# Output projection: its first tile inside the last group of heads, more banks and row buffers, loads further ahead

**Trace summary.** How to read it: one execution, slowest core, us unless ns; L and a number is a source line. 1 busy time by engine, 2 the same in 40 slices (tenths; PEclk the granted TensorE clock), 3 DMA queues, 4 the chain that set the end, 5 groups by cost and what they waited for, 6 DMA issues and landing times.

```text
span 3439.4 us, 47929 instructions
## 1 busy us (share of the span) xinstructions
PE 3313.1 (96%) x17648; PEld 1371.8 (40%) x17648; DVE 2424.7 (70%) x3450; ACT 1989.6 (58%) x2949; POOL 1966.8 (57%) x690
## 2 busy tenths in 40 slices
PE   3899999999999999989999999999999999999788
PEld 2444444444444444442333333333333333333233
DVE  6676666666666666668787777877877878776144
ACT  3444444444444444433787777877877878778411
POOL 0322232323232323223999999999999999999600
PEclk8899999999999999996999999999999999999999
DMA  4122222222222222224333333332333333331277
GB/s 169 71 71 94 84 87 78 89 89 89 78 82 94 85 82 78 86 71 84 71 72 79 76 74 71 78 77 67 83 72 67 85 70 67 85 73 42 92 261 255
DMA packets 375958, 307.64 MB, mean 89 GB/s; under 512 B 300672, under 2 KB 317056, under 8 KB 365440
## 3 DMA queue, kind: packets, MB, share of 16 engines
q1 hardware_dynamic: 375744, 304.69, 31.9%
HBM read 96.99 MB, written 139.46 MB: 69 GB/s over the span
## 4 chain that ended last, share of the span: by engine, by line
PE 46%; DMA 3%; DVE 2%; issue 1%; POOL 1%; ACT 1%; SPq 0%; POOLq 0%; ACTq 0%; DVEq 0%
PE es_for_maxima_and_scores L1058 14%; PE outputs L1049 14%; PE es_for_maxima_and_scores L1037 13%; PE misc L1082 5%; DMA k_stackT<-attention_scratch 2%; DMA out<-q_stackT 2%; DVE half_maxima L973 1%; POOL probs_sum L894 1%; PE es_for_maxima_and_scores L1115 1%; DVE q_stackT L1009 0%; ACT k_stackT L932 0%; ACT probs L926 0%; DVE q_stackT L1015 0%; DMA q_stackT<-stack_scratch 0%; PE misc L1066 0%
## 5 line engine op out<-in xcount | busy, mean ns | idle before, releaser
L973 DVE TENSOR_REDUCE half_maxima<-es_for_maxima_and_scores 128x1 f32<-128x512 f32 x2048 | 1275.6, 682 | 324.4 <-PE es_for_maxima_and_scores L1058 324.3
L926 ACT ACTIVATE probs<-es_for_maxima_and_scores,scalars 128x512 f32<-128x512 f32 x2048 | 1253.6, 692 | 379.7 <-PE es_for_maxima_and_scores L1037 377.2
L894 POOL TENSOR_TENSOR probs_sum<-probs_sum,probs 128x2048 f32<-128x2048 f32 x256 | 1164.0, 4547 | 27.8
L1058 PE MATMUL es_for_maxima_and_scores<-k_stackT,q_stackT 96*128 96x512 f16 x2048 | 800.4, 392 | 12.1 <-DMA q_stackT<-stack_scratch 11.1
L1037 PE MATMUL es_for_maxima_and_scores<-q_stackT,k_stackT 98*128 98x512 f16 x2048 | 778.2, 383 | 5.9 <-ACT probs L926 4.5
L1049 PE MATMUL outputs<-probs,v_rows 128*32 128x512 f32 x4096 | 541.1, 600 | 3.1 <-ACT probs L926 0.8
L402 POOL TENSOR_TENSOR gelu_sum<-gelu_sum,gelu_out 128x1024 f32<-128x1024 f32 x96 | 254.8, 2654 | 451.5 <-ACT gelu_out L577 451.5
L1058 PEld LDWEIGHTS es_for_maxima_and_scores<-k_stackT,q_stackT 96*128 96x128 f16 x2048 | 199.7, 98 | 603.9 <-DVE half_maxima L973 447.4
L640 PE MATMUL psA<-x_hi,ternary_fcT 128*128 128x512 f16 x1024 | 389.9, 381 | 1.4 <-DVE x_lo L448 1.4
L640 PE MATMUL psA<-x_lo,ternary_fcT 128*128 128x512 f16 x1024 | 389.8, 381 | 0.0
L652 PE MATMUL psC<-ternary_projT,h_lo 128*128 128x512 f16 x1024 | 388.0, 379 | 0.0
(11 more groups left out here) (126 smaller groups left out, 3175.8 us busy)
## 6 DMA issues: line engine op xcount, KB each, us to landing
stack_scratch<-hi_hi_lo_hi_rows SPq DMA_DIRECT2D x32, 1536.0 KB, 5.1
stack_scratch<-hi_hi_lo_hi_rows SPq DMA_DIRECT2D x32, 576.0 KB, 6.0
v_scratch<-v_rows_out SPq DMA_DIRECT2D x32, 576.0 KB, 6.9
x_rows<-in_L_attn_x SPq DMA_DIRECT2D x16, 1024.0 KB, 4.8
x_plus_ffn_scratch<-x_rows SPq DMA_DIRECT2D x16, 1024.0 KB, 3.9
v_rows<-v_scratch SPq DMA_DIRECT2D x32, 512.0 KB, 4.0
inverse_denominators<-denominators_scratch SPq DMA_DIRECT2D x256, 64.0 KB, 2.0
attention_scratch<-out_normed SPq DMA_DIRECT2D x64, 256.0 KB, 2.1
```

What stands on the lines that cost most here:

```text
L894: nc.gpsimd.tensor_tensor(acc[:, hf], pr[:, 0] if j == 1 else acc[:, hf], pr[:, j], ALU.add).then_inc(added, 1)
L926: nc.scalar.activation(pr[:, w % 8, h, :], psS[:, bank(g, HG * w + h), :], ACT.Exp, scale=keep["scal"]["escale"]).then_inc(exp_done, 1)
L973: nc.vector.tensor_reduce(mx[:, slot(n, 2), h, t, kh:kh + 1], psX[:, bank(n, r), :], axis=AX.X, op=ALU.max).then_inc(max_done, 1)
L1058: nc.tensor.matmul(psX[:, bank(n, r), :], qT[0:STACK, slot(n, 4), h, t * P:(t + 1) * P], kT[0:STACK, slot(n, 4), h, kh * BANK:(kh + 1) * B ...
```

**Timings so far.**

| what | value |
|---|---|
| time, median of 3 runs | 3440.56 us (3439.92 to 3441.74) |
| the profiled execution: time, span | 3441.16 us, 3439.4 us |
| TensorE, VectorE, ScalarE, GpSimd busy | 96%, 70%, 58%, 57% |
| mean granted clock of TensorE | 0.981 |
| bytes over the main DMA queue | 304.69 MB |

**Reference program.**

```python
xn = layernorm(x)
qkv = einsum('bld,ed->ble', xn, W_qkv)            # reshaped (b, 3, H, L, D_H) without a transpose
attn = softmax(einsum('bhqd,bhkd->bhqk', Q, K) * D_H ** -0.5)
out = einsum('bhqk,bhkd->bhqd', attn, V).transpose(0, 2, 1, 3).reshape(b, L, D_IN)
result = x + einsum('bld,ed->ble', out, W_o) + ffn(xn)   # ffn: two ternary products, gelu between
```

**Change tried.** The first projection tile is computed inside the last group of heads, one matmul behind each score matmul in units 2 to 13; its two inputs are loaded in the group before, and the first two tiles are split into high and low in eight parts. The products go round six banks instead of four. The sums get ten row buffers instead of two, eight of them in the memory of the probabilities. Loads of x + ffn run four tiles ahead, loads of attention tiles three tiles ahead in program order (two buffers as before), and nothing waits for a store to land until its buffer is used again. The last group's denominators move behind the middle of tile 1, and their inversion and spreading to tiles 1 and 2.

```diff
--- before.py
+++ after.py
@@ -683,6 +683,11 @@
 QK_LOAD = {0: 0, 3: 1, 6: 2, 9: 3}
 ONES_LOAD = 12
 ROWS_AT = 14
+TILES = B * L // TT
+HIGH_AT = 0
+LOW_AT = 1
+PROJECT_AT = 2
+AHEAD = 4
 
 
 def attention_output_stage(nc, stack_dram, v_dram, ot_dram, den_dram, yx_dram, out, keep):
@@ -692,8 +697,8 @@
     v_flat = v_dram.rearrange("b t e -> b (t e)")
     v_first = (2 * H * L) * DH - (L - TT) * E3
     ot_v = ot_dram.rearrange("(b g) f p q -> b f p g q", g=HG)
-    yx_v = yx_dram.rearrange("(b f i p) d -> b f p i d", p=P, f=2, i=4)
-    out_v = out.rearrange("b (f i p) d -> b f p i d", p=P, f=2, i=4)
+    yx_v = yx_dram.rearrange("(t i p) d -> t p i d", p=P, i=4)
+    out_v = out.rearrange("b l d -> (b l) d").rearrange("(t i p) d -> t p i d", p=P, i=4)
     with ExitStack() as ctx:
         sb = lambda name, shape, dt=F32: ctx.enter_context(nc.sbuf_tensor(name, shape, dt))
         sem = lambda name: ctx.enter_context(nc.semaphore(name))
@@ -713,7 +718,7 @@
         rows = sb("maxima_rows", [HG * KT_N, 2, P], F16)
         ones = sb("unit_rows", [2, HG * L], F16)
         psXS = ctx.enter_context(nc.psum_tensor("scores_for_maxima_and_scores", [P, 6, BANK], F32))
-        psX, psS, psP = psXS[:, 0:3], psXS[:, 3:6], psXS[:, 0:4]
+        psX, psS = psXS[:, 0:3], psXS[:, 3:6]
         psO = ctx.enter_context(nc.psum_tensor("outputs", [P, BANK], F32))
         psM = ctx.enter_context(nc.psum_tensor("misc", [P, BANK], F32))
         qk_loaded = [[sem(f"qk_loaded{k}{h}") for h in range(HG)] for k in range(2)]
@@ -730,12 +735,12 @@
         ot_stored = [sem("ot_stored0"), sem("ot_stored1")]
         ot = [kT[:, f].rearrange("p h l -> p (h l)").bitcast(F32).rearrange("p (g q) -> p g q", g=HG) for f in range(2)]
         y = [qT[:, f].rearrange("p h l -> p (h l)").bitcast(F32).rearrange("p (i d) -> p i d", i=4) for f in range(2)]
+        y += [pr[:, (t - 2) % 8] for t in range(2, TILES)]
         oth = [kT[:, 2, 2 * f:2 * f + 2, :].rearrange("p a (g q) -> p (a g) q", q=BANK) for f in range(2)]
         otl = [qT[:, 2, 2 * f:2 * f + 2, :].rearrange("p a (g q) -> p (a g) q", q=BANK) for f in range(2)]
-        ps = psP
         ot_loaded = [sem("ot_loaded0"), sem("ot_loaded1")]
-        y_loaded = [sem("y_loaded0"), sem("y_loaded1")]
-        out_stored = [sem("out_stored0"), sem("out_stored1")]
+        y_loaded = [sem(f"y_loaded{k}") for k in range(AHEAD)]
+        out_stored = [sem(f"out_stored{k}") for k in range(AHEAD)]
         ot_hi, ot_lo = sem("ot_hi_ready"), sem("ot_lo_ready")
         full, summed = sem("projection_full"), sem("summed")
         block = ctx.enter_context(nc.Block())
@@ -767,6 +772,18 @@
             body(-1, range(UNITS))
             for g in range(GROUPS):
                 body(g, range(UNITS))
+
+        def product_bank(n):
+
+            return n % 3 if n < 4 else n % 6
+
+        def product_bank_free(n):
+
+            return next((k + 1 for k in range(n - 1, -1, -1) if product_bank(k) == product_bank(n)), 0)
+
+        def halves(t, i=3):
+
+            return 4 * t + i + 1 if t < 2 else t + 7
 
         def exists(g):
             return not isinstance(g, int) or 0 <= g < GROUPS
@@ -831,8 +848,26 @@
                     sp.dma_start(rden[32 * h:32 * h + 32, hf, :],
                                  den_dram[1][hf][h:h + 1, :].to_broadcast([32, BANK])).then_inc(inv_loaded, 16)
 
-            def load_out_tile(b, f):
-                sp.dma_start(ot[f], ot_v[b][f]).then_inc(ot_loaded[f], 16)
+            def load_out_tile(t):
+                if t >= 2:
+                    sp.wait_ge(ot_lo, halves(t - 2))
+                if t >= TILES - 2:
+                    sp.wait_ge(ot_stored[t % 2], 16 * GROUPS)
+                sp.dma_start(ot[t % 2], ot_v[t // 2][t % 2]).then_inc(ot_loaded[t % 2], 16)
+
+            def load_sum(t):
+                if t == 2:
+                    sp.wait_ge(pv_done, UNITS * GROUPS)
+                    sp.wait_ge(added, 2 * (POOLED - 1) * GROUPS)
+                if t == 2 + POOLED:
+                    sp.wait_ge(d_full, 2 * GROUPS)
+                if t >= 10:
+                    sp.wait_ge(out_stored[t % AHEAD], 16 * ((t - 8) // AHEAD + 1))
+                sp.dma_start(y[t], yx_v[t]).then_inc(y_loaded[t % AHEAD], 16)
+
+            def store_sum(t):
+                sp.wait_ge(summed, 4 * t + 4)
+                sp.dma_start(out_v[t], y[t]).then_inc(out_stored[t % AHEAD], 16)
 
             def store_ot(g, hf):
                 sp.wait_ge(on_ready, lin(g, 2, hf + 1))
@@ -854,34 +889,35 @@
                         collect(*due(COLLECT, g, w))
                     if due(SPREAD, g, w):
                         spread(*due(SPREAD, g, w))
+                    if g == GROUPS - 2 and w == 10:
+                        sp.wait_ge(s_full, PER_GROUP * (GROUPS - 2))
+                        for t in range(2):
+                            load_out_tile(t)
+                            load_sum(t)
 
             for h in range(HG):
                 load_qk(0, h)
             sp.wait_ge(ones_set, 1)
             load_ones(0)
             groups(sp, body)
-            for f in range(2):
-                load_out_tile(0, f)
-                sp.dma_start(y[f], yx_v[0][f]).then_inc(y_loaded[f], 16)
+            load_out_tile(2)
+            load_sum(2)
+            load_sum(3)
             store_ot(GROUPS - 1, 0)
             collect(GROUPS - 1, 1)
-            spread(GROUPS - 1, 1)
-            store_ot(GROUPS - 1, 1)
-            for b in range(1, B):
-                for f in range(2):
-                    sp.wait_ge(ot_lo, 2 * (b - 1) + f + 1)
-                    if b == B - 1:
-                        sp.wait_ge(ot_stored[f], 16 * GROUPS)
-                    load_out_tile(b, f)
-                    sp.wait_ge(summed, 8 * (b - 1) + 4 * f + 4)
-                    sp.dma_start(out_v[b - 1][f], y[f]).then_inc(out_stored[f], 16)
-                    sp.wait_ge(out_stored[f], 16 * b)
-                    sp.dma_start(y[f], yx_v[b][f]).then_inc(y_loaded[f], 16)
-            for f in range(2):
-                sp.wait_ge(summed, 8 * B - 4 + 4 * f)
-                sp.dma_start(out_v[B - 1][f], y[f]).then_inc(out_stored[f], 16)
-            for f in range(2):
-                sp.wait_ge(out_stored[f], 16 * B)
+            for t in range(TILES):
+                if t + 3 < TILES:
+                    load_out_tile(t + 3)
+                if t + AHEAD < TILES:
+                    sp.wait_ge(summed, 4 * t + 4)
+                    load_sum(t + AHEAD)
+                store_sum(t)
+                if t == 1:
+                    spread(GROUPS - 1, 1)
+                if t == 2:
+                    store_ot(GROUPS - 1, 1)
+            for k in range(AHEAD):
+                sp.wait_ge(out_stored[k], 16 * (TILES // AHEAD))
 
         @block.gpsimd
         def _(pool):
@@ -926,10 +962,15 @@
                 nc.scalar.activation(pr[:, w % 8, h, :], psS[:, bank(g, HG * w + h), :], ACT.Exp,
                                      scale=keep["scal"]["escale"]).then_inc(exp_done, 1)
 
-            def high_tile(b, f):
-                act.wait_ge(ot_loaded[f], lin(b, 16, 16))
-                wait(act, full, lin(b, 8, 4 * f - 4))
-                nc.scalar.copy(oth[f], ot[f]).then_inc(ot_hi, 1)
+            def high_tile(t):
+                act.wait_ge(ot_loaded[t % 2], 16 * (t // 2 + 1))
+                wait(act, full, 4 * t - 4)
+                nc.scalar.copy(oth[t % 2], ot[t % 2]).then_inc(ot_hi, 1)
+
+            def high_part(t, i):
+                act.wait_ge(ot_loaded[t], 16)
+                cols = slice(i * P, (i + 1) * P)
+                nc.scalar.copy(oth[t][:, :, cols], ot[t][:, :, cols]).then_inc(ot_hi, 1)
 
             def out_raw(g, hf):
                 act.wait_ge(pv_done, lin(g, UNITS, 8 * hf + 8))
@@ -953,15 +994,15 @@
                         out_raw(shift(g, -1), 1)
                     if w == 8:
                         out_raw(g, 0)
+                    if g == GROUPS - 1 and HIGH_AT <= w < HIGH_AT + 8:
+                        high_part((w - HIGH_AT) // 4, (w - HIGH_AT) % 4)
 
             groups(act, body)
             out_raw(GROUPS - 1, 1)
-            high_tile(0, 0)
-            high_tile(0, 1)
-            denominators(GROUPS - 1, 1)
-            with act.Fori(1, B) as b:
-                for f in range(2):
-                    high_tile((b, 1, 0), f)
+            for t in range(2, TILES):
+                high_tile(t)
+                if t == 2:
+                    denominators(GROUPS - 1, 1)
 
         @block.vector
         def _(dve):
@@ -991,8 +1032,28 @@
                 wait(dve, inv_stored, lin(g, 32, 16 * hf - 16))
                 nc.vector.reciprocal(rfew[:, hf, :], few[:, hf, :]).then_inc(inverted, 1)
 
+            def low_tile(t):
+                dve.wait_ge(ot_hi, halves(t))
+                nc.vector.tensor_tensor(otl[t % 2], ot[t % 2], oth[t % 2], ALU.subtract).then_inc(ot_lo, 1)
+
+            def low_part(t, i):
```

(88 more changed lines are left out.)

**Predicted.** It took TensorE's projection waits, from a queue awaiting its stores, as the main bound behind a last group with few matmuls. Sum: 3440.6 - 30.7 - 10.5 - 4 + 3 + 1 = 3399 us, range 3391 to 3412 us.

**After the run.** The kernel now needs 1.1% less time.

| | before | after |
|---|---|---|
| median | 3440.24 us (3436.09 to 3441.74, 4 runs) | 3403.05 us (3401.95 to 3404.14, 4 runs) |
| ratio to before, 95% interval | | 0.9893 (0.9881 to 0.9906) |
| profiled execution: span | 3439.4 us | 3401.5 us |
| mean granted clock of TensorE | 0.981 | 0.98 |

The kernel became 37.2 us faster. The spans of the two profiled executions differ by 37.9 us.

What follows compares the result with a forecast made beforehand.

Steps and rivals of the forecast that it cites:

- The chain runs through stores and attention loads, because the queue waits for a store to land: Output projection: attention-tile loads and output stores, 23.8% and 23.5% of the last 240 us, lie on the chain.
- The last group costs 3 us more, with the conversions into high and low parts hidden: Last group of heads: four more matmuls in twelve units, about 2.8 to 3.0 us a unit; conversions hidden on ScalarE, VectorE.
- transfers inside the last group: Last group: tile DMA and conversions could hold up GpSimd's sums and the exponentials by 15 us; slower outcome's chance 0.03.
- the waits (30.7 us): Projection: TensorE waits 25.8 us for low halves of tiles and 4.9 us for a free bank; nearly all go.
- tile 0 (10.5 us): One projection tile's 10.5 us leaves the stretch behind the last group and moves into that group.
- the clock (4 us): Slow clock behind the projection's idle start (0.83 in 3250:3260) goes, by estimate 4 us in all.
- 1 us for the third tile: Added for the third tile's load, which stands behind the last group's denominators in the queue: 1 us.
- 4.9 us for a free bank: Projection: TensorE's wait for a free bank, part of the 30.7 us of which nearly all was to go.
- The DMA has to hold 300 GB/s: Projection: 3 MB in each 10.5 us fits barely; if not, a tile takes 11 us and the time is 3407.
- the slower outcome, 3448 us: Last group held up by 15 us and projection still at 11.6 us a tile: about 3448 us; chance of slower 0.03.

**Why the prediction was right, and which of its terms were off.**

The forecast was 3399 us with a range of 3391 to 3412 us, and 3403.05 us was measured: the direction, the main cause and nearly the size were right, but the terms inside the sum were less good than the sum. The last group of heads was put 6 us too short and the stretch behind it 2.7 us too long; that these errors partly cancelled is luck.

**The main cause of the 37.2 us.** The projection no longer waits for each output store to land. In the kernel before, the program of the one DMA queue awaited every 1 MB store (9.2 us as a median) before it issued anything else, and a tile took about 11.6 us while its 48 matmuls take 10.4 us. With that single wait put back into the changed kernel, its ten row buffers and its loads ahead left as they are, the time rose by 19.2 us, from 3403.05 to 3422.22 us, and a tile took 11.5 to 11.8 us again. The row buffers are what makes it possible to leave the wait out: with two of them, each reused behind its own store, the kernel took 3429.05 us.

**The second cause.** The first of the sixteen projection tiles has its products inside the last group of heads, where they fit. With these products and their sums put behind the group, and the last denominators one tile earlier, but all else as changed, the kernel took 3411.52 us, 8.5 us more.

**The rest.** 9.5 us of the gain (37.2 - 19.2 - 8.5) were not separated by a run of their own; what they are made of is read from the traces alone. The projection used to begin with 7.5 us of waiting for its first tile, lost 4.9 us to a late inversion of denominators, and ran part of that stretch at a reduced clock: 0.51 in the ten microseconds from 3230 us, 0.83 in those from 3250 us and again from 3270 us. All of that is gone. Together this is worth more than 9.5 us, and a new loss of 6.6 us, below, is taken off.

**"The chain runs through stores and attention loads, because the queue waits for a store to land": right, but taking the loads out of the chain alone gains nothing.** In the kernel before, with the attention loads alone issued one tile earlier, they left the chain and the time was 3439.83 us, no change. The awaited stores then followed each other every 11.7 us by themselves, and each took 10.7 instead of 9.2 us, with two loads issued just ahead of it. The chain of waits names the limit that is reached, not the one just behind it.

**The last group costs 3 us more, with the conversions into high and low parts hidden: the 3 us failed.** The group ended 9.0 us later. The step had two parts and both were mis-sized, in opposite ways. The matmuls were priced by counting how full the group would be (2.8 to 3.0 us a unit); with them taken out, the group ended only 0.8 us earlier, so they ran almost wholly in gaps that TensorE had anyway. The conversions were hidden, as forecast: with the loads moved away and products, sums and conversions all in the group, it ended 0.8 us later than in the kernel before. The other part was not in the sum at all: the 4 MB of early loads. They were issued in unit 10 of the group before, just ahead of an 8 KB store that the same queue awaits, and of the maxima rows behind it. The wait grew from 1.2 to 7.7 us, the rows went out 4.9 us later, TensorE stood still 4.9 us, and the next 10 us ran at a mean granted clock of 0.66, part of them at the lower of the two levels 1.2 and 2.4 GHz. With the same loads ten units earlier, both the stall and the slow stretch were gone, the group ended 8.2 us earlier and the kernel took 3396.47 us. A kernel without any product in the group, but with the loads where the change puts them, had the stall too (5.4 us). The prediction did name transfers inside the last group as a danger, but for GpSimd's sums and the exponentials; what they held up was the maxima rows.

**The tail: forecast 44.2 us less, measured 46.9 us less.** The tail is the stretch from the group's last output products to the end. The forecast is the sum of the waits (30.7 us), tile 0 (10.5 us) and the clock (4 us), less 1 us for the third tile. This was 2.7 us too little and hid part of the error in the group. The waits fell by 28.7 us, and one tile is 10.4 us; the remaining 7.8 us (46.9 - 28.7 - 10.4) stand where the sum had 3 us (4 - 1). The term that was too small is most likely the clock, for which one window was read, where three of this stretch ran below full. These are the other two, in the kernel before (TensorE, weight loads, VectorE, ScalarE, GpSimd; clock, DMA share, GB/s):

```profile
3230.00:3240.00 10.00, 4.78 (x12) 1.74 (x13) 4.66 (x2) 3.80 (x2) 2.92 (x2) 0.51 0.87 323
3270.00:3280.00 10.00, 9.10 (x35) 3.84 (x36) 2.93 (x4) 1.90 (x1) 0.00 (x0) 0.83 0.94 313
```

**"4.9 us for a free bank": gone, but not by the banks.** With four banks instead of six in the changed kernel the time was 3403.12 us. By the trace before, the wait came from VectorE, which stood idle 13.02 us before the inversion of the last denominators while four finished rows lay in their banks. The Trainium skill, Perfetto Trace Analysis, section Matmul Optimizations, asks to use all eight PSUM banks for parallelism; no gain of two more shows here, since TensorE never waited for a sum with four.

**The DMA has to hold 300 GB/s and does so, "barely": it does, and not barely.** Over 90 us of the projection the DMA moved 321 GB/s at a share of 0.88, and TensorE was busy 89.84 of those 90 us. In the ten microseconds from 3280 us it moved 395 GB/s, so there was more room than the 300 GB/s that were read from the kernel before.

**The price of the slower outcome, 3448 us, does not follow from its terms.** The prediction named as the way to a slower kernel a last group longer by 15 us and a projection that keeps its old pace. With fifteen tiles at 11.6 instead of 10.5 us these give about 3431 us (3399 + 15 + 16.5). 3448 us comes out only if all 30.7 us of waits and the slow clock stay as well.

**The early loads, once more.** The Trainium skill, DMA: Bandwidth & Descriptors, Rules for kernel authors, says to issue a transfer early and wait for its semaphore late. This case agrees, 3422.22 us with an immediate wait against 3403.05 us with a late one. The same case bounds it: early also means ahead of someone, and 4 MB ahead of an awaited 8 KB cost 6.6 us by the medians.

**What to carry to other kernels.**

A queue whose program awaits its own stores has a pace of its own, store latency plus issues, whatever the order of the loads around it (here 11.5 to 11.8 us a tile in each of the four kernels that awaited them); compare that round with the compute of a tile, and if it is longer, take the wait out by giving the stored buffer time, rather than moving loads. When bulk loads are moved forward into a busy stage, look for small transfers which that stage awaits on the same queue, and put the bulk where none follows until it has landed: issued 4 us ahead of an awaited 8 KB the 4 MB stalled it, issued 14 us ahead they did not. Work put into a stage whose engine has gaps between waits costs far less than its busy time (here 0.8 us for 10.4 us): measure the gaps, not the number of instructions.

**What the runs showed of the hardware.**

The VectorE subtractions in the last group took far longer than alone. The first ran while GpSimd was waiting and took 0.69 us; the next four took 16.33 us together, with GpSimd's sums running beside them (timeline of VectorE, after):

```profile
3186.65 0.69 DVE L1042 TENSOR_TENSOR q_stackT<-k_stackT 128x512 f16<-128x512 f32 x1 [6.59 <-ACT k_stackT L973]
3189.49 16.33 DVE L1042 TENSOR_TENSOR q_stackT<-k_stackT 128x512 f16<-128x512 f32 x4 [2.14 <-ACT k_stackT L973]
```

The groups of instructions of the same stretch give means of 3942 ns for the eight subtractions and 4685 ns for GpSimd's sums, which took 4553 ns over the whole kernel. So a subtraction took nearly as long as a whole sum, and GpSimd lost little. The Trainium skill, SBUF — State Buffer, section Who interferes with whom, says that a VectorE instruction with two SBUF inputs and a GpSimd instruction that reads SBUF exclude each other for a whole instruction; the trace agrees, with 0.69 us alone and 4.1 us each (16.33 / 4) beside sums of 4.7 us. TensorE shows no wait for these subtractions in the changed kernel; VectorE had no maxima to take in the last group.

The duration of a 1 MB store depends on what is issued around it: the median from issue to landing was 9.2 us in the kernel before, 10.7 us with loads issued just ahead of each, and 10.5 us in the changed kernel, where no one waits for it.
